# Five of 32 products by C on GpSimd, and an earlier softplus, in a state-space stage

## The edit

In units 10 to 13 and 19 of each step the scan writes its states over the increments in SBUF, and GpSimd, not VectorE, multiplies them by C in place, after it has made the drive of two units later. The decay slot of such a unit is free once it is scanned. A second semaphore counts GpSimd's products. The projections for B, C and dt, the softplus of the next step, the projections of z and those of the output are assigned to other units.

```diff
--- before.py
+++ after.py
@@ -685,17 +685,19 @@
     assert seq == P and inner_chunks == 2 * chunks == 8 and rows == 64 and pairs == 4 and taps == 4
     assert steps % 2 == 0 and rank % 32 == 0
 
-    PE_HEADS, PE_OUT_LAST, PE_TURN, PE_IN_X, PE_X, PE_DT = (0, 2), 3, 6, (8, 9, 10, 12), 18, (20, 22)
-    PE_IN_Z, PE_OUT = (13, 14, 15, 16, 23, 24, 26, 28), (27, 29, 31)
+    PE_HEADS, PE_OUT_LAST, PE_TURN, PE_IN_X, PE_X, PE_DT = (0, 2), 3, 6, (8, 9, 10, 12), 16, (18, 20)
+    PE_IN_Z, PE_OUT = (13, 14, 15, 17, 22, 23, 25, 26), (27, 28, 30)
     POOL_DT_U1, POOL_DT_H1, POOL_DT_U2, POOL_DT_U3, POOL_RSTD, POOL_OUT = 0, 3, 6, 8, 5, 11
-    POOL_LOW = (27, 31)
+    POOL_LOW = (25, 31)
     POOL_DT_H0 = 30
     ACT_LOG1, ACT_SQUARES, ACT_XN, ACT_XN_T, ACT_SCALE, ACT_TAP, ACT_U = 1, 8, 7, 9, 13, (11, 12, 14, 16), 17
-    ACT_Z, ACT_DBC, ACT_ABS, ACT_EXP = (18, 19, 26, 31), 21, (23, 25), (24, 26)
-    ACT_ROUND, ACT_LOG0, ACT_GATE = (24, 27), 28, 4
+    ACT_Z, ACT_DBC, ACT_ABS, ACT_EXP = (18, 20, 26, 29), 19, (21, 24), (22, 25)
+    ACT_ROUND, ACT_LOG0, ACT_GATE = (22, 29), 27, 4
     ACT_FIRST_Z = (0, 1, 2)
     DVE_SUM, DVE_X1, DVE_CONV = 5, (2, 4), (11, 12, 13, 15)
     LATE_GROUPS = 3
+    POOL_C = (10, 11, 12, 13, 19)
+    C_BEHIND = 2
 
     bc_dram = nc.dram_tensor("bc_scratch", (steps, 2 * states, T), F32).ap()
 
@@ -772,7 +774,7 @@
         decay_ready = sem("b_decay_ready")
         drive_ready = sem("b_drive_ready")
         scanned = sem("b_scanned")
-        y_part = sem("b_y_part")
+        y_part, y_part_pool = sem("b_y_part"), sem("b_y_part_pool")
         summed = sem("b_summed")
         y_ready = sem("b_y_ready")
         out_ready, sum_ready = sem("b_out_ready"), sem("b_sum_ready")
@@ -797,6 +799,14 @@
 
         def z_bank(n):
             return 1 if n == 0 else 2
+
+        on_vector = [m for m in range(units) if m not in POOL_C]
+
+        def wait_for_c_product(eng, i, m):
+            if m in POOL_C:
+                eng.wait_ge(y_part_pool, i * len(POOL_C) + POOL_C.index(m) + 1)
+            else:
+                eng.wait_ge(y_part, i * len(on_vector) + on_vector.index(m) + 1)
 
         def run_steps(eng, front, body, finish):
 
@@ -859,7 +869,7 @@
                     sp.dma_start(x1[:], x_v[j]).then_inc(x_loaded, 16)
                 for g in range(groups - LATE_GROUPS, groups):
                     if not first:
-                        sp.wait_ge(y_part, (i - 1) * units + LAST_PAIR_AT + g + 1 + 2)
+                        wait_for_c_product(sp, i - 1, LAST_PAIR_AT + g)
                     load_bc(i, g)
                 if not last:
                     store_x1(j)
@@ -869,7 +879,7 @@
                 if not last:
                     store_bc(j)
                     for g in range(groups - LATE_GROUPS):
-                        sp.wait_ge(y_part, i * units + LAST_PAIR_AT + g + 1 + 2)
+                        wait_for_c_product(sp, i, LAST_PAIR_AT + g)
                         load_bc(j, g)
 
             def finish():
@@ -928,6 +938,12 @@
                 pool.wait_ge(log_added, j * 2 + h + 1)
                 pool.tensor_tensor(dt_half(par, h), dt_half(par, h), e_neg[h], ALU.add).then_inc(dt_ready, 1)
 
+            def c_product(i, m):
+                pool.wait_ge(scanned, i * units + m + 1)
+                pool.tensor_tensor(drive[:, m % 4], drive[:, m % 4],
+                                   bc[:, m % groups, 1].unsqueeze(2).to_broadcast([P, SG, 2, T]), ALU.mult
+                                   ).then_inc(y_part_pool, 1)
+
             def make_dt_u(j, par, p):
                 pool.wait_ge(dt_ready, j * 2 + p // 2 + 1)
                 pool.wait_ge(u_ready, j + 1)
@@ -955,6 +971,8 @@
                         drive[:, m % 4], dt_u[:, 2 * p:2 * p + 2, :].unsqueeze(1).to_broadcast([P, SG, 2, T]),
                         bc[:, g, 0].unsqueeze(2).to_broadcast([P, SG, 2, T]), ALU.mult
                     ).then_inc(drive_ready, 1)
+                    if m - C_BEHIND in POOL_C:
+                        c_product(i, m - C_BEHIND)
                     if m == POOL_DT_U1:
                         make_dt_u(i, par, 1)
                     if m == POOL_DT_H1:
@@ -1092,7 +1110,12 @@
                 j = i + 1
                 for m in range(units):
                     p, g = m // groups, m % groups
-                    act.wait_ge(y_part, i * units + m + 1)
+                    if not first or m >= 2:
+                        k, n = (i, m - 2) if m >= 2 else (i - 1, units + m - 2)
+                        if n in POOL_C:
+                            act.wait_ge(scanned, k * units + n + 1)
+                        else:
+                            wait_for_c_product(act, k, n)
                     if m % (units // 2) == 0:
                         act.wait_ge(dt_ready, i * 2 + p // 2 + 1)
                     slot = decay[:, m % 2].rearrange("p (q t) -> p q t", t=seq)
@@ -1149,7 +1172,6 @@
         @block.vector
         def _(dve):
             chain = Chain(dve, dve_order)
-            dve.sem_inc(y_part, 2)
             dve.sem_inc(y_ready, 1)
             dve.wait_ge(ready, 7)
 
@@ -1233,21 +1255,23 @@
                     p, g = m // groups, m % groups
                     dve.wait_ge(decay_ready, i * units + m + 1)
                     dve.wait_ge(drive_ready, i * units + m + 1)
-                    dve.tensor_tensor_scan(decay[:, m % 2], decay[:, m % 2],
-                                           drive[:, m % 4].rearrange("p n c t -> p (n c t)"),
+                    increments = drive[:, m % 4].rearrange("p n c t -> p (n c t)")
+                    state = increments if m in POOL_C else decay[:, m % 2]
+                    dve.tensor_tensor_scan(state, decay[:, m % 2], increments,
                                            0.0, ALU.mult, ALU.add).then_inc(scanned, 1)
                     if g == 0:
                         if p > 0:
                             end_pair(i, par, p - 1)
                         elif not first:
                             end_pair(i - 1, 1 - par, pairs - 1)
-                    dve.wait_ge(scanned, i * units + m + 1)
-                    if p == 0:
-                        dve.wait_ge(bc_loaded[g], i * 32 + 32)
-                    dve.tensor_tensor(drive[:, m % 4],
-                                      decay[:, m % 2].rearrange("p (n c t) -> p n c t", c=2, t=T),
-                                      bc[:, g, 1].unsqueeze(2).to_broadcast([P, SG, 2, T]),
-                                      ALU.mult).then_inc(y_part, 1)
+                    if m not in POOL_C:
+                        dve.wait_ge(scanned, i * units + m + 1)
+                        if p == 0:
+                            dve.wait_ge(bc_loaded[g], i * 32 + 32)
+                        dve.tensor_tensor(drive[:, m % 4],
+                                          decay[:, m % 2].rearrange("p (n c t) -> p n c t", c=2, t=T),
+                                          bc[:, g, 1].unsqueeze(2).to_broadcast([P, SG, 2, T]),
+                                          ALU.mult).then_inc(y_part, 1)
                     if not first and m == DVE_SUM:
                         add_input(i - 1, 1 - par, False)
                     if last:
@@ -1377,7 +1401,7 @@
                             c = 2 * p + cc
                             pe.matmul(y_ps[:, cc * T:(cc + 1) * T], d_diag[:, c], u[:, par, c, :],
                                       start=(cc == 0), stop=False, skip_group_check=True)
-                    pe.wait_ge(y_part, i * units + m + 1 + 2)
+                    wait_for_c_product(pe, i, m)
                     for s in range(SG):
                         ins = pe.matmul(y_ps[:], ident[:], drive[:, m % 4, s].rearrange("p c t -> p (c t)"),
                                         start=False, stop=(g == groups - 1 and s == SG - 1), skip_group_check=True)
```

## The program it belongs to

```python
x, z = jnp.split(jnp.einsum('bld,ed->ble', Z, in_proj_w), 2, axis=-1)
x = jax.nn.silu(_causal_dw_conv(x, conv_w, conv_b))
dt, Bm, Cm = jnp.split(jnp.einsum('bld,ed->ble', x, x_proj_w), [DTR, DTR + DS], axis=-1)
dt = jax.nn.softplus(jnp.einsum('blr,dr->bld', dt, dt_proj_w) + dt_proj_b)
deltaA = jnp.exp(dt[..., None] * -jnp.exp(A_log))
deltaBx = dt[..., None] * Bm[:, :, None, :] * x[..., None]

def step(h, xs):
    dA, dBx, C = xs
    h = dA * h + dBx
    return (h, jnp.einsum('bdn,bn->bd', h, C))
...
y = ys.transpose(1, 0, 2) + x * D
y = y * jax.nn.silu(z)
return jnp.einsum('bld,ed->ble', y, out_proj_w)
```

## Baseline

| | |
|---|---|
| time, median of 3 runs | 4093.0 us (4092.38 to 4093.88) |
| profiled execution, its time and its span | 4091.41 us, 4089.6 us |
| busy over the span: PE, DVE, ACT, POOL | 3861.8, 2863.6, 1739.5, 1153.3 us |
| window 2500 to 3400 us, lowest and highest busy DVE in 100 us | 91.19, 98.64 us |
| the same for PE | 86.99, 94.29 us |
| the same for POOL | 63.51, 81.74 us |
| the same for ACT | 62.22, 77.22 us |
| granted PE clock there | 0.97 to 1.00 of full speed |

### One profiled run, no edit

The page is one execution under the profiler, slowest core; times in us unless marked ns, Lnnn a source line. Parts: engine busy times, 40 slices in busy tenths (PEclk is TensorE's granted clock), DMA queues, the critical chain, the costliest instruction groups (busy, mean ns, idle before and its releaser), DMA issues. The chain is left out here.

```text
span 4089.6 us, 83418 instructions
## 1 busy us (share of the span) xinstructions
PE 3861.8 (94%) x34816; PEld 2797.5 (68%) x34816; DVE 2863.6 (70%) x3017; ACT 1739.5 (43%) x3466; POOL 1153.3 (28%) x547
## 2 busy tenths in 40 slices
PE   8999999999999999999999978999999998699998
PEld 6777877777777787777777755454545553387876
DVE  5667657667666766666776656999999999754433
ACT  2324424423432441442343236776777767322221
POOL 1111111011111111101111104777787678410000
PEclk9999999999999999999999988999999999899999
DMA  4110110010111011101011021210222111220000
GB/s 152 38 42 28 38 52 31 28 50 30 39 39 42 28 38 51 32 28 50 30 38 40 29 99 57 52 53 21 62 57 57 29 44 47 71 77 27 31 21 16
DMA packets 96789, 183.73 MB, mean 45 GB/s; under 512 B 8337, under 2 KB 12817, under 8 KB 96434
## 3 DMA queue, kind: packets, MB, share of 16 engines
q1 hardware_dynamic: 96434, 178.27, 13.9%
HBM read 152.82 MB, written 25.43 MB: 44 GB/s over the span
## 5 line engine op out<-in xcount | busy, mean ns | idle before, releaser
L238 POOL TENSOR_TENSOR c_lo<-c_raw,c_hi 128x2048 fp32r<-128x2048 f32 x64 | 294.5, 4601 | 1972.8 <-DVE c_hi L341 1972.8
L954 POOL TENSOR_TENSOR b_drive<-b_dt_u,b_bc 128x1024 f32<-128x1024 f32 x256 | 600.6, 2359 | 253.0 <-PE b_y L1382 211.9
L429 DVE TENSOR_TENSOR prob_sums<-prob_sums,probs 128x1024 f32<-128x1024 f32 x480 | 566.6, 1222 | 114.0 <-ACT probs L313 114.0
L402 DVE TENSOR_REDUCE max_parts<-scores 128x2 f32<-128x1024 f32 x512 | 601.5, 1217 | 40.2 <-PE scores L563 40.2
L313 ACT ACTIVATE probs<-scores 128x512 f32<-128x512 f32 x1024 | 529.0, 604 | 213.9 <-PE scores L594 213.9
L1236 DVE TENSOR_TENSOR_SCAN b_decay<-b_decay,b_drive 128x1024 f32<-128x1024 f32 x256 | 585.5, 2287 | 19.7 <-ACT b_decay L1103 18.5
L1382 PE MATMUL b_y<-b_drive,b_ident 128*128 128x512 f32 x1024 | 502.4, 619 | 94.6 <-DVE b_drive L1247 94.4
L394 DVE SCALAR_TENSOR_TENSOR k_lo<-scores,bk_sb,k_hi 128x512 fp32r<-128x512 f32 x256 | 192.2, 751 | 564.4 <-ACT k_hi L298 564.4
L298 ACT ACTIVATE k_hi<-scores,bk_sb 128x512 fp32r<-128x512 f32 x256 | 176.3, 689 | 603.7 <-PE scores L515 603.7
L1103 ACT ACTIVATE b_decay<-b_dt,b_a 128x254 f32<-128x254 f32 x1024 | 425.0, 461 | 0.4
L306 ACT COPY v_sb<-scores 128x512 f32<-128x512 f32 x240 | 140.8, 587 | 668.0 <-PE scores L515 668.0
(11 more groups left out here) (220 smaller groups left out, 6278.5 us busy)
## 6 DMA issues: line engine op xcount, KB each, us to landing
c_raw<-in_ctx SPq DMA_DIRECT2D x64, 1024.0 KB, 5.1
b_bc<-bc_scratch SPq DMA_DIRECT2D x128, 256.0 KB, 4.4
q_scratch<-v_sb SPq DMA_DIRECT2D x4, 1024.0 KB, 4.3
q_raw<-q_scratch SPq DMA_DIRECT2D x16, 256.0 KB, 5.1
q_raw<-in_x SPq DMA_DIRECT2D x16, 256.0 KB, 2.9
x_scratch<-q_raw SPq DMA_DIRECT2D x16, 256.0 KB, 5.7
attn_scratch<-attn_out_sb SPq DMA_DIRECT2D x16, 256.0 KB, 2.0
b_attn<-attn_scratch SPq DMA_DIRECT2D x8, 512.0 KB, 4.1
```

Source lines behind the costliest of these rows:

```text
L238: pool.tensor_tensor(c_lo[:, slot], c_raw[:], c_hi[:, slot].bitcast(F32), ALU.subtract).then_inc(c_lo_ready, 1)
L402: dve.tensor_reduce(max_parts[:, g, 2 * pair:2 * pair + 2, s], max_banks[:, 2 * pair:2 * pair + 2, :], AX.X, ALU.max).then_inc(max_taken, 1)
L429: dve.tensor_tensor(part, part, probs[:, u % 4], ALU.add).then_inc(summed, 1)
L954: pool.tensor_tensor(drive[:, m % 4], dt_u[:, 2 * p:2 * p + 2, :].unsqueeze(1).to_broadcast([P, SG, 2, T]), bc[:, g, 0].unsqueeze(2).to_br ...
```

## On the chip

New time over old: 0.9975, so close to no change.

The changed kernel takes 4081.69 us (median of 8 runs, 4078.28 to 4083.98) against 4092.86 us before: a ratio of 0.9975 (95% interval 0.9966 to 0.9983). It is faster by 11 us where 38 were forecast. The profiled execution after has a span of 4079.5 us.

What follows compares the result with a forecast made beforehand. VectorE was taken to set the pace, busy 96.30 of 100 us, with TensorE the second limit. At most 47 us saved, less 5 to 10 lost at TensorE, gave likeliest 38 us saved, 4055 us, range 4043 to 4078 us.

Steps and rivals of the forecast that it cites:

- the moves as free: Projections and softplus steps moved to other units keep their work and only change which unit carries it; no cost counted.
- A unit without its product saves the scan's distance, 1.17 us: On VectorE, a unit without its product costs the scan alone, 2.29 in place of 3.46 us; at most 47 us.
- TensorE and GpSimd eat 5 to 10 us of that: Where TensorE projects x, it waits for GpSimd before its sums; 5 to 10 of the 47 us are lost there.
- GpSimd can just keep up: Units 11 to 13: drive plus product on GpSimd take 4.7 us, VectorE needs about 4.9; lead of two units.
- The softplus steps are free: Moved softplus steps keep their work and only change which unit carries it; ScalarE gets its decay slot back earlier.
- The other side, slower, at 4141 us: GpSimd stalls on scans it needs, each product lands in VectorE's chain with 2.36 us: 4141 us; chance of slower 0.07.

## Afterwards

### Why the prediction was wrong

The direction was right and the saving was 11 us, not 38. Main cause: one of the moved projections on TensorE. The prediction took the moves as free ("keep their work and only change which unit carries it"), with no term for them, and this step failed. The change puts the third output projection of a step, 3.6 us, after unit 30 instead of 31. TensorE takes its work in order, so that projection now stands ahead of the sum of unit 31, and VectorE, which needs this sum to close the pair, waits 2.8 us at the start of each of seven steps; in six of them 0.8 us come back, since a wait at unit 2 then falls away. With the output projections alone put back to units 27, 29 and 31 the kernel took 4062.6 us, ratio 0.9933 to the kernel before in place of 0.9975: it saves 27 us in place of 11, so 16 returned. The time then lies in the range that was forecast, but 27 us is still short of 38. The other 11 are TensorE's wait for GpSimd, sized too small, units 21 to 28, and GpSimd's pace in the last step, as below. With the moves alone and no product on GpSimd it was 9.7 us slower than before.

Point by point:

- **A unit without its product saves the scan's distance, 1.17 us.** Right, and a little low: those units fell by 1.26 to 1.30 us, 6.4 us in each of seven steps. A scan into SBUF (2276 ns) is no slower than one into PSUM (2288 ns), and without a product behind it the next scan starts after 2.20 us. The last step saved only 3.0. All five units of all steps saved 47.7 us; 47 were forecast.
- **TensorE and GpSimd eat 5 to 10 us of that.** The mechanism was right; the size was off. It named TensorE's sums waiting for GpSimd. The loss shows at unit 16, where VectorE waits for sums, and was 12.7 us; 13.3 with the output projections put back. GpSimd's product lasts 2.35 us, VectorE's 1.22; TensorE idles ahead of the sum of unit 12 and has no idle time from there to unit 22. With the products of units 12 and 13 back on VectorE (and the output projections put back) unit 16 lost nothing and the ratio was 0.9934, against 0.9933 with all five: two of the five save nothing that these runs can tell. A further 2.5 us were lost at unit 8, 1.7 of them in the last step, where the granted clock was low.
- **GpSimd can just keep up.** True for VectorE where a convolution stands beside the scan (4.7 to 4.8 us per unit on either). The forecast that GpSimd has 118 of 124 us of a step filled was too high: it starts from the window in which GpSimd is busiest, 81.74 of 100 us, where the mean from 2500 to 3400 us is 73.9; after the change it is 84.6. In the last step there is no convolution; drive plus product, 4.61 us, then set the pace of units 13 to 15, which took 3.46 us before. The sum had no term for it: with the output projections put back and five products on GpSimd that step lasts 113.9 us, with three 109.0, and in the kernel before 111.7.
- **The softplus steps are free.** Units 21 to 28, which carry them, lose 0.6 us per step. Units 21 and 22 now wait for ScalarE's decay (4.49 and 4.80 us in place of 3.46), and unit 28 gains 1.8. The wait comes from TensorE: ScalarE stands idle 1.39 us for the projection of dt, which the change had also moved. With all products on VectorE it waits 0.77 us there, and the same moves gained 1.1 us: what an earlier place is worth depends on the pace around it.
- **The other side, slower, at 4141 us.** It did not happen: VectorE's waits for GpSimd's drive were 5.3 us in all between 2600 and 3545 us of the span.

The five products alone, in the old places, took 4059.57 us, 30.2 us less than before. Products and moves do not add up: 30.2 less 9.7 is 20.5, measured 11.2. In the traces of the stage 12.4 us are missing so, and units 21 to 28 hold 10.3 of them: in seven steps they gain 7.8 us with the moves alone, lose 1.5 with the products alone and lose 4.0 with both. Which of the moves there does it is open, since neither the softplus nor the projection of dt was moved by itself.

On contention, the Trainium skill, "SBUF — State Buffer", section "Who interferes with whom", says that a VectorE instruction with at most one SBUF input, outside the two-port modes, does not contend with GpSimd. The trace agrees: the scan and the product on VectorE read one operand from PSUM, and they kept their times (2287 to 2288 ns and 1222 to 1223 ns) while GpSimd's busy time rose from 1153.3 to 1244.5 us.

### What to carry to other kernels

When work is moved between slots of an engine that takes it in order, look at what stands behind it: a block of 3.6 us ahead of the sum that another engine waits for cost that engine 2.9 us, and behind it 0.8. Work handed to a slower engine shortens the path only by what the next consumer does not then wait; here two of five handed products bought nothing that could be measured. Read the last step by itself, since the balance between engines is another one there.

### What was not expected of the hardware

In the last step of the changed kernel TensorE's granted clock fell. Two windows of it (length, busy us of PE, PEld, DVE, ACT, POOL; clock; DMA), then three sums of four matmuls from its timeline:

```profile
3400.00:3500.00 100.00, 70.00 (x134) 26.35 (x132) 86.25 (x53) 55.56 (x142) 85.55 (x40) 0.88 0.03 8
3429.00:3439.00 10.00, 8.28 (x12) 3.36 (x11) 8.28 (x6) 5.31 (x16) 6.28 (x5) 0.50 0.00 1
```

```profile
3427.68 2.53 PE L1406 MATMUL b_y<-b_drive,b_ident 128*128 128x512 f32 x4 [2.67 <-DVE b_drive L1271]
3431.14 3.78 PE L1406 MATMUL b_y<-b_drive,b_ident 128*128 128x512 f32 x4 [0.93 <-DVE b_drive L1271]
...
3454.51 1.98 PE L1406 MATMUL b_y<-b_drive,b_ident 128*128 128x512 f32 x4 [1.17 <-POOL b_drive L943]
```

The clock was 0.88 of full speed in the window of 100 us and 0.98 in the same window before. When it fell, TensorE had just stood idle 2.67 us for a product of VectorE, not of GpSimd. After the same idle time the clock fell in the kernel before too, but for 3.4 us and not for 10; why it stayed low longer is not shown. The same four matmuls took 3.78 us in one place and 1.98 in another, about the ratio of the two clock levels, 1.2 and 2.4 GHz. With the output projections put back it was 0.91 there with five products on GpSimd and 0.97 with three.
